# A sandwich block on eight cores: V behind each transposed tile, Wv first and Q later, part of Wo beside the last head, and the LN2 statistics reordered

**Trace summary.** The page is one execution under the profiler, slowest core; times in us unless marked ns, Lnnn a source line. Parts: engine busy times, 40 slices in busy tenths (PEclk is TensorE's granted clock), DMA queues, the critical chain, the costliest instruction groups (busy, mean ns, idle before and its releaser), DMA issues.

```text
span 2299.7 us, 39596 instructions; the slowest of 8 cores (2288.9 to 2299.7 us)
## 1 busy us (share of the span) xinstructions
PE 2212.1 (96%) x14776; PEld 1190.0 (52%) x14776; DVE 1038.8 (45%) x1494; ACT 1318.0 (57%) x1531; POOL 154.5 (7%) x296
## 2 busy tenths in 40 slices
PE   4999999999999999899999999999999999999996
PEld 3676676667766644444444444444444444444443
DVE  5544545455544435644444454444443222322335
ACT  4544444444444432676677766677766665666694
POOL 0000000000000000000000000000000000000011
PEclk9999999999999999999999999999999999999998
DMA  9688777888778563777767677776774444545487
GB/s 248 185 230 260 231 234 232 238 233 229 245 236 243 143 159 113 222 244 257 237 227 245 230 248 247 238 238 226 245 248 155 142 146 129 174 135 169 146 248 255
DMA packets 105148, 489.26 MB, mean 213 GB/s; under 512 B 11720, under 2 KB 11736, under 8 KB 79360
## 3 DMA queue, kind: packets, MB, share of 16 engines
q1 hardware_dynamic: 63360, 331.38, 44.2%
q0 software_dynamic: 41600, 155.34, 24.5%
HBM read 503.45 MB, written 16.78 MB: 226 GB/s over the span
## 4 chain that ended last, share of the span: by engine, by line
PE 92%; DVE 3%; DMA 2%; issue 1%; ACT 1%; DVEq 0%; ACTq 0%; SPq 0%; POOL 0%; POOLq 0%
PE R L1293 38%; PE R L1353 19%; PE R L1122 14%; PE R L1135 10%; PE R L1213 3%; PE R L1248 3%; PE R L1200 3%; DMA x1t<-xs 2%; DVE bst L807 1%; PE R L1147 1%; DMA wq<-WqL 1%; PE R L1220 0%; DVE x L801 0%; DVE x L803 0%; PE R L1104 0%
## 5 line engine op out<-in xcount | busy, mean ns | idle before, releaser
L1293 PE MATMUL R<-h_T,tt 128*128 128x512 bf16 x4032 | 870.8, 379 | 0.0
L1293 PEld LDWEIGHTS R<-h_T,tt 128*128 128x128 bf16 x4032 | 394.3, 98 | 475.1
L990 ACT ACTIVATE strip<-R 128x512 bf16<-128x512 f32 (+3 forms) x384 | 183.0, 489 | 391.8 <-DVE R L671 272.6
L1135 PE MATMUL R<-wv,arena_a 128*128 128x128 bf16 x4096 | 255.5, 220 | 4.7 <-DVE Vb L614 3.7
L1122 PE MATMUL R<-arena_a,wk 128*128 128x512 bf16 x1024 | 247.1, 379 | 3.8 <-DVE Kb L609 2.4
L1135 PEld LDWEIGHTS R<-wv,arena_a 128*128 128x128 bf16 x4096 | 241.3, 98 | 16.5 <-issue 6.1
L1009 ACT ACTIVATE tt<-fs,s_up 128x1024 bf16<-128x1024 f32 x126 | 143.7, 1140 | 137.9 <-PE R L1293 137.9
L765 DVE TENSOR_TENSOR tt<-tt,G_b 128x1024 bf16<-128x1024 bf16 x126 | 87.2, 692 | 174.7 <-ACT G_b L1012 174.7
L765 DVE TENSOR_TENSOR tt<-tt,strip 128x1024 bf16<-128x1024 bf16 x126 | 87.2, 692 | 142.1 <-ACT strip L1012 142.1
L1122 PEld LDWEIGHTS R<-arena_a,wk 128*128 128x128 bf16 x1024 | 97.3, 98 | 99.8 <-issue 5.7
L833 DVE TENSOR_REDUCE absP<-arena_x 128x1 f32<-128x2048 f32 x64 | 145.1, 2278 | 0.0
(11 more groups left out here) (205 smaller groups left out, 2490.2 us busy)
## 6 DMA issues: line engine op xcount, KB each, us to landing
arena_x<-DownR SPq DMA_DIRECT2D x64, 1024.0 KB, 8.4
fs<-UpL SPq DMA_DIRECT2D x126, 512.0 KB, 5.2
fs<-GateL POOLq DMA_DIRECT2D x126, 512.0 KB, 6.8
arena_x<-UpL SPq DMA_DIRECT2D x32, 1024.0 KB, 6.6
arena_x<-GateL SPq DMA_DIRECT2D x32, 1024.0 KB, 7.3
abx<-UpL SPq DMA_DIRECT2D x32, 1024.0 KB, 6.9
abx<-GateL SPq DMA_DIRECT2D x32, 1024.0 KB, 7.4
fs<-DownR SPq DMA_DIRECT2D x64, 512.0 KB, 3.8
```

Source lines behind the costliest of these rows:

```text
L990: s.activation(pst[e % 4][:, 0:nt * 128], bank[e % 3][:, 0:nt * 128], AF.Exp).then_inc(sx, 1)
L1135: ins = t.matmul(bank_of(n)[:, (c % 4) * 128:(c % 4 + 1) * 128], h_Tv[:, dc, c * 128:(c + 1) * 128], wv[h % 2][:, dc * 128:(dc + 1) * 128] ...
L1293: ins = t.matmul(reg[:, t0:t1], w_t[:, dc * 128:(dc + 1) * 128], h2_Tv[:, dc, t0:t1], start=(dc == 0 and t0 % 512 == 0), stop=(dc == DC - ...
```

**Old kernel.**

| what | before |
|---|---|
| median of 3 runs | 2302.17 us |
| the profiled execution, its time | 2301.2 us |
| its span (slowest core) | 2299.7 us |
| spans of the 8 cores | 2288.9 to 2299.7 us |
| TensorE matmul busy | 2212.1 us (96%) |
| ScalarE busy | 1318.0 us (57%) |
| VectorE busy | 1038.8 us (45%) |
| chain that ended last | TensorE 92%, VectorE 3%, DMA 2%, issue 1%, ScalarE 1% |

**Computes.**

```python
def attn(x, Wq, Wk, Wv, Wo):            # HEADS = 16, x: (4, 2048, 2048)
    q, k, v = [(x @ W).reshape(B, T, H, Dh) for W in (Wq, Wk, Wv)]
    scores = jnp.einsum('bthd,bshd->bhts', q, k)
    scores = scores * jnp.tril(jnp.ones((T, T)))
    p = jax.nn.softmax(scores / T ** 0.5, axis=-1)
    out = jnp.einsum('bhts,bshd->bthd', p, v).reshape(B, T, H * Dh)
    return out @ Wo
def ffn(x, W_up, W_gate, W_down):       # 8192 experts' columns, ternary weights
    up   = jnp.einsum('bsd,ed->bse', x, ternary_quant(W_up))
    gate = jnp.einsum('bsd,ed->bse', x, ternary_quant(W_gate))
    return jnp.einsum('bse,de->bsd', jax.nn.silu(up) * gate, ternary_quant(W_down))
x = x + layernorm(attn(layernorm(x), Wq, Wk, Wv, Wo))
x = x + layernorm(ffn(layernorm(x), W_up, W_gate, W_down))
```

**Change tried.** V of tiles 0 to 3 is computed right behind the transposes of each tile instead of behind the fourth. Wv is asked for without waiting for the first tile's statistics, Wk behind those of the second tile (before: the fourth), and Wq behind those of the eighth (before: the seventh). The order of the blocks becomes V0, K0, V1, K1, Q0, V2, Q1, K2, V3, K3. Beside 22 steps of the last head TensorE accumulates heads 0 to 7 of one 512-column block of the first output half for all 8 row tiles; VectorE copies these sums to `attn_half` and later adds the sums of heads 8 to 15 to them, where ScalarE had evacuated the whole. In LN2 both statistics of the next tile and their aggregation stand ahead of the shift of the present tile, and ScalarE copies tile 6 of the transposed rows before the last scale.

```diff
-    for b_ in range(4):
-        for kind_ in "vkq" if b_ < 2 else "vk":
-            for h_ in (0, 1):
-                unit[kind_, h_, b_] = len(unit)
+    for kind_, b_ in (("v", 0), ("k", 0), ("v", 1), ("k", 1), ("q", 0), ("v", 2), ("q", 1), ("k", 2), ("v", 3), ("k", 3)):
+        for h_ in (0, 1):
+            unit[kind_, h_, b_] = len(unit)
...
+    def wo_parts(e):
+        i = e - (NE - NH)
+        return range(i * 2 * QT // (NH - 2), (i + 1) * 2 * QT // (NH - 2)) if 0 <= i < NH - 2 else range(0)
...
         # GpSimd
-            g.wait_ge(l1_mv, 1)
             for h in (0, 1):
                 g.dma_start(out=wv[h], in_=WvR[h]).then_inc(wv_in[h], 16)
-            g.wait_ge(l1_mv, 4)
+            g.wait_ge(l1_mv, 2)
             for h in (0, 1):
                 g.dma_start(out=wk[h], in_=WkL[h]).then_inc(wk_in[h], 16)
-            g.wait_ge(l1_mv, 7)
+            g.wait_ge(l1_mv, 8)
             for h in (0, 1):
                 g.dma_start(out=wq[h], in_=WqL[h]).then_inc(wq_in[h], 16)
...
         # VectorE
+            def copy_o(qk):
+                n = unit["o", qk]
+                v.wait_ge(pj, n + 1)
+                v.tensor_copy(attn_half[:, qk * hD:qk * hD + 512], bank_of(n)).then_inc(ev, 1)
...
+            for i in range(TT):
+                if i in (4, 5):
+                    copy_k(i - 4, 0)
+                elif i in (8, 9):
+                    copy_k(i - 8, 1)
+                elif 10 <= i < 14:
+                    copy_q(i % 2, (i - 10) // 2)
+                elif i >= 14:
+                    copy_k(i - 14, 2)
                 ev1(i)
+                if i + 1 < TT:
+                    nm1(i + 1)
+                if i + 2 < TT:
+                    st1(i + 2)
...
-                qk, db = divmod(u, 2)
-                v.wait_ge(we, u + 1)
-                v.bn_stats(ast[:, qk * 24 + db * 6:qk * 24 + db * 6 + 6],
-                           attn_half[:, u * 512:(u + 1) * 512]).then_inc(a_st, 1)
+                qk, db = u // 2, 1 - u % 2
+                half = attn_half[:, qk * hD + db * 512:qk * hD + (db + 1) * 512]
+                if db == 0:
+                    v.wait_ge(wm, u + 1)
+                    v.tensor_tensor(half, half, bank[u % 4], ALU.add).then_inc(wd, 1)
+                    v.wait_ge(wd, qk + 1)
+                else:
+                    v.wait_ge(we, qk + 1)
+                v.bn_stats(ast[:, qk * 24 + db * 6:qk * 24 + db * 6 + 6], half).then_inc(a_st, 1)
...
-            wo_st(0, 0)
-            for qk in range(QT):
-                wo_st(qk, 1)
+            def wo_mv(qk):
+                for db in (0, 1):
+                    wo_st(qk, db)
                 v.wait_ge(a_st, 2 * QT + 2 * qk + 2)
                 v.bn_aggr(lnm[0][:, 2 * qk:2 * qk + 2], ast[:, qk * 24:qk * 24 + 24]).then_inc(a_mv, 1)
+            wo_mv(0)
+            for qk in range(QT):
...
                 if qk + 1 < QT:
-                    wo_st(qk + 1, 0)
+                    wo_mv(qk + 1)
                 v.wait_ge(b_rs, qk + 1)
...
         # ScalarE
-            for u in range(2 * QT):
+            for u in range(0, 2 * QT, 2):
                 s.wait_ge(wm, u + 1)
-                s.activation(attn_half[:, u * 512:(u + 1) * 512], bank[u % 4], AF.Identity).then_inc(we, 1)
+                s.activation(attn_half[:, u * 512 + 512:u * 512 + 1024], bank[u % 4], AF.Identity).then_inc(we, 1)
...
                 if qk >= 2:
                     copy_h2(qk - 2)
+                if qk == QT - 1:
+                    copy_h2(QT - 2)
                 rs(qk, b_mv, b_ln, b_rs, 1, epsb[:, 0:1])
             norm2(QT - 1)
-            copy_h2(QT - 2)
             signs(1)
...
         # TensorE
             for i in range(4):
                 tr1(i)
-            for i in range(4):
                 tiles_v(i)
-            for b in (0, 1):
-                for j in range(4):
-                    proj("kkqq"[j], j % 2, b, range(DC))
-                    tr1(4 * b + j + 4)
-                for j in range(4):
-                    tiles_v(4 * b + j + 4)
-            for h in (0, 1):
-                proj("k", h, 2, range(DC))
-                tr1(12 + 2 * h)
-                tr1(13 + 2 * h)
+            for j in (0, 1):
+                proj("k", j, 0, range(DC))
+                tr1(4 + j)
+            for i in (4, 5):
+                tiles_v(i)
+            for i in (6, 7):
+                tr1(i)
+                tiles_v(i)
             for j in range(4):
-                tiles_v(12 + j)
+                proj("kkqq"[j], j % 2, 1 - j // 2, range(DC))
+                tr1(8 + j)
+            for i in range(8, 12):
+                tiles_v(i)
+            for j in range(4):
+                proj("qqkk"[j], j % 2, 1 + j // 2, range(DC))
+                tr1(12 + j)
+            for i in range(12, TT):
+                tiles_v(i)
             for h in (0, 1):
                 proj("k", h, 3, range(DC))
...
+            def wo_part(qk, dcs):
+                n = unit["o", qk]
...
+                for dc in dcs:
+                    ins = t.matmul(bank_of(n), outheads[:, dc * TQ + qk * 128:dc * TQ + (qk + 1) * 128],
+                                   wo1[:, dc * hD:dc * hD + 512], start=(dc == 0), stop=(dc == 7))
...
+                for n in wo_parts(e):
+                    wo_part(n // 2, range(4 * (n % 2), 4 * (n % 2) + 4))
                 values(e)
-            turned(H - 1)
...
+            out_proj(0, 0, 1, wo1, 0, range(8))
+            turned(H - 1)
+            t.wait_ge(wo_in[2], 16)
+            t.wait_ge(wo_in[3], 16)
+            out_proj(0, 0, 1, wo1, 0, range(8, DC - 1))
             t.wait_ge(*copied["t", H - 1])
-            for u in range(2 * QT):
+            out_proj(0, 0, 1, wo1, 0, range(DC - 1, DC)).then_inc(wm, 1)
+            for u in range(1, 2 * QT):
                 if u >= 4:
-                    t.wait_ge(we, u - 3)
-                out_proj(0, u // 2, u % 2, wo1, u % 4)
+                    t.wait_ge((we, wd)[u % 2], u // 2 - 1)
+                out_proj(0, u // 2, 1 - u % 2, wo1, u % 4, range(8 * (u % 2), DC)).then_inc(wm, 1)
```

More of the change, by code:

```diff
@@ L268, in build_program @@
     wo_in = [S(f"wo_in{i}") for i in range(8)]
-    wm, we = S("wm"), S("we")
+    wm, we, wd = S("wm"), S("we"), S("wd")
     x2_x, x2_y = [S(f"x2_x{i}") for i in range(4)], [S(f"x2_y{i}") for i in range(4)]
@@ L323, in build_program @@
                 unit[kind_, h_, b_] = len(unit)
+        for n_ in wo_parts(e_):
+            if n_ % 2 == 1:
+                unit["o", n_ // 2] = len(unit)
     unit["t", H - 1] = len(unit)
@@ L631, in _ @@
             st1(1)
-            for i in range(4):
-                ev1(i)
-                nm1(i + 1)
-                st1(i + 2)
-            for b in (0, 1):
-                for j in range(4):
[L638 to L655, removed]
+            for i in range(TT):
[7 more added lines that the diff above has]
+                    copy_k(i - 14, 2)
+                ev1(i)
+                if i + 1 < TT:
+                    nm1(i + 1)
+                if i + 2 < TT:
+                    st1(i + 2)
             v.wait_ge(l1_xn, TT)
@@ L704, in _ @@
                         copy_k(h, b)
+                for n in wo_parts(e):
+                    if n % 2 == 1:
+                        copy_o(n // 2)
                 h, i = divmod(e, NH)
@@ L754, in _ @@
                 parts(wi)
[L755 to L759, removed]
             def add_signs(ec):
@@ L768, in _ @@
             for u in range(2 * QT):
-                qk, db = divmod(u, 2)
-                v.wait_ge(we, u + 1)
-                v.bn_stats(ast[:, qk * 24 + db * 6:qk * 24 + db * 6 + 6],
-                           attn_half[:, u * 512:(u + 1) * 512]).then_inc(a_st, 1)
+                qk, db = u // 2, 1 - u % 2
[7 more added lines that the diff above has]
+                v.bn_stats(ast[:, qk * 24 + db * 6:qk * 24 + db * 6 + 6], half).then_inc(a_st, 1)
+                if u == 1:
+                    v.wait_ge(sp, 1)
+                    means(bank[7][0:1, 0:4], 0, 2)
+                if u == 3:
+                    v.wait_ge(sp, 2)
+                    spread(s_up, bank[6][:, 0:1])
+                    spread(s_gate, bank[6][:, 1:2])
                 if u == 8:
@@ L954, in _ @@
             rs1(1)
-            for i in range(4):
+            for i in range(TT):
                 ev1(i)
[L957 to L961, removed]
-                for h in (0, 1):
-                    copy_v(h, b)
-                for j in range(4):
[L965 to L975, removed]
+                if i + 1 < TT:
+                    xn(i + 1)
+                if i + 2 < TT:
+                    rs1(i + 2)
+                if i in (3, 7, 11):
+                    for h in (0, 1):
+                        copy_v(h, i // 4)
             absum((1,))
@@ L1223, in values @@
                     ins.then_inc(pb, 1)
+            def wo_part(qk, dcs):
+                n = unit["o", qk]
+                if dcs[0] == 0:
+                    free(n)
```

(33 more changed lines are left out.)

**After the run.** The edit saved 1.3% of the run time.

The median fell from 2302.38 us (4 runs) to 2273.97 us (4 runs): the ratio is 0.9874, with a 95% interval of 0.9861 to 0.9888, so 28.4 us less.

A forecast was written before the change was run, and what follows sets the result against it. TensorE, busy 96% of the span, was taken to bound the kernel, so only its idle stretches could be won back. The terms 12 + 5 + 2 + 4 = 23 us gave 2279 us, with 2268 to 2291.

The forecast's parts named there:

- The prediction's first step: Whole kernel: TensorE is busy 96% of the span, so the change can only win back its idle stretches, three where it acts.
- Start: First stage: V, K work fills TensorE's gaps; bounded by 93 us of transfers, it ends near 119 us instead of 131, 12 less.
- Wv at once delays the first tile by perhaps 3 us, most of it hidden: First stage: asking for Wv at once delays the first tile by perhaps 3 us, mostly hidden behind the later transfers.
- Last head: Last head: 64 moved Wo matmuls, some 14 us, fill TensorE's 7.2 us idle; dependencies leave some gaps open, 5 us less.
- LN2 loop: LN2: doing the next statistics first saves about 0.4 us a tile on VectorE, but TensorE caps that: 2 us.
- Tail: End of LN2: with the copy of tile 6 ahead of the last scale, the 4.3 us wait goes: 4 us.
- The strongest way to the other side: Start: Wv delays input tiles, Wq still holds TensorE 11.9 us; start loses 10 us, VectorE adds cost the rest: 2308 us; slower 0.03.

**Why the prediction was right, and where its terms were off.**

The kernel became 28.4 us faster (2302.38 to 2273.97 us); 23 us were forecast, and the time lies in the range given. The cause is the one that was argued: TensorE bounds the kernel, and the change put work into its idle stretches in three places. The largest part, 10 us, is the work of the output projection put beside the last head: with that part alone taken back the kernel took 2283.7 us instead of 2273.9. With the first stage alone taken back it took 2280.6 us, with both LN2 edits taken back 2283.2 us. These three sum to 25.7 us of the 28.4; the rest of 2.7 us is of the size by which runs of one kernel scatter (0.5 to 5 us here), and no run settles it. By TensorE's timelines on eight cores the four stretches give 7.7, 10.1, 3.2 and 7.7 us, 28.7 together, and all the rest of the program +0.2 and -0.2 us. TensorE's idle time in the four fell by 20.1 us. The prediction's first step, that the change can only win back idle time, left out the other 8.6 us, in which the same matmuls took less time.

- *Start, 12 us forecast, 7.7 measured.* The step that failed is the bound: that sixteen input tiles and six weight columns, 93 us of transfers, with over 20 us of work behind them, would set the end of the stage near 119 us. In the trace after, transfers are on the chain that ends last only up to 34.4 us; from 39 us on it is nearly all TensorE's own work. On the slowest core TensorE works 93.9 us in this stage of 124.1 us and is idle for 30.2: for 13.9 until the first tile is normalised, and for 14.5 in six waits of V for ScalarE's copy of a transposed tile. Two of these (6.6 and 2.8 us) come because ScalarE's order has the next tile's scale ahead of the copy, and that tile had landed late. The other four, 1.26 us each, belong to a serial chain of 4.4 us a tile: the copy (1.02 us), the normalisation of the next tile behind it (2.08 us), and that tile's transposes. From 62.8 us on TensorE was full (60.0 of 61.3 us) and could gain nothing more, so the first score came at 122.6 us, before at 130.3. The 93 us were also added up wrongly: they are 23 MB with a weight column at the 1 MB that it has in memory, but the rate of 247 GB/s counts it at the 512 KB that land. With 20 MB the same sum gives 81 us of transfers and an end near 107 us, so two errors partly cancelled, and that the term came as near as it did is luck. What did hold: the wait for Wq (3.6 to 12.5 us on the cores before) went.
- *Wv at once delays the first tile by perhaps 3 us, most of it hidden.* It was the second tile: the first tile's statistics begin as before (7.1 to 9.5 us), the second's at 16.3 to 19.7 us, where it had been 11.9 to 13.5. The Trainium skill, page "DMA: Bandwidth & Descriptors", section "Queues, rings and completion order", states that each transfer engine takes turns between the queues that have work for it; that Wv on its own queue takes time from the input tiles beside it agrees, by these 5 us. The delay was not hidden: through ScalarE's order it holds V of the first tile for 6.6 us, until 22.3 us on the slowest core, where Wv had landed at 15.7 and 20.2. But a later request costs more: with Wv asked for behind the first tile again, the second tile was early, V waited 12 us for Wv, and the first score came 2.6 us later. Whether the copy ahead of the next tile's scale would save some of the 6.6 us was not tried.
- *Last head, 5 us forecast, 10.1 measured.* The mechanism was right, and the idle time won back is near the forecast: from the last projection to the first LN2 transpose TensorE idles 3.1 us instead of 9.2. What the sum left out is the slow clock at the joint behind the head: before, four waits of 0.7 to 1.3 us followed each other there, the granted clock stood at 0.50 (1.2 of 2.4 GHz) from 814.8 to 821.5 us, and the first 32 matmuls of the output projection took 9.29 us where 7.07 is usual. Eight matmuls ahead of the last transposes and seven behind them cover the last two of the waits; with them alone put back the stretch was 2.3 us longer.
- *LN2 loop, 2 us forecast, 3.2 measured.* A tile takes 7.95 us instead of 8.50. The wait that the forecast pointed at, 0.85 us of VectorE ahead of the first normalisation's shift, is still there with 0.73 us; what went is another, of 0.31 us ahead of the second one's shift, which now stands where VectorE waits anyway. TensorE capped the gain, as forecast, but a little higher: its 2.5 us of idle time in the loop went to 0.0.
- *Tail, 4 us forecast, 7.7 measured.* The 4.3 us wait for the copy of tile 6 went (0.5 left), as forecast, but its price is more than its length. With the copy put back TensorE waited 3.66 us and the same 48 matmuls took 2.1 us more, at a mean granted clock of 0.54 and 0.76 in the two stretches in which they ran. The forecast left the clock out. The new order of the statistics adds a little: with both LN2 edits undone the tail was 24.7 us, with the copy alone put back 23.9, with neither 17.4.
- *The strongest way to the other side*, that Wv holds up the tiles and Wq still holds TensorE, came about in its first half only. Wq was asked for at 56.7 us on the slowest core and its first column landed at 69.7 us, but the first Q comes at 73.7 us there, behind K and V of the first eight tiles, so no wait for it is left.

So three of four terms were too low and the start too high, and the misses partly cancelled in the sum. In the last head and the tail, the two terms that were furthest too low, an idle stretch of TensorE was priced by its length alone, and the slower matmuls behind it were not counted.

**What to carry to other kernels.**

Where one engine bounds the kernel, list its idle stretches and put independent work of its own into each; price a stretch as its length plus what the first matmuls behind it take over their usual time, which the timeline shows. A bound by bytes holds only if the trace's chain runs through transfers to the end of the stage: look for the serial chain per tile beside it, here a copy and a normalisation on one engine. Work that needs nothing of the last result, such as the first half of a sum over heads, can fill the joint between two stages. Where an engine's order is fixed, look also at what stands ahead of a copy that others wait for: one late tile held back, through ScalarE's order, the work on the tile before it.

**What the runs showed of the hardware that was not expected.**

Waits of about 1 us were followed by a lower granted clock, but not every time. In the changed kernel the last head begins on every core with waits of 0.58 and 1.05 us. Core 4, then core 5:

```profile
789.57 0.59 PE L1224 MATMUL R<-Vb,strip 128*128 128x129 bf16 x4 [1.05 <-ACT strip L995]
...
790.39 1.91 PE L1243 MATMUL R<-wo,arena_bc 128*128 128x512 bf16 x4
```

```profile
786.10 0.39 PE L1224 MATMUL R<-Vb,strip 128*128 128x129 bf16 x4 [1.05 <-ACT strip L995]
...
786.55 1.03 PE L1243 MATMUL R<-wo,arena_bc 128*128 128x512 bf16 x4
```

On core 4 the granted clock stood at 0.50 (1.2 of 2.4 GHz) from 789.3 to 792.5 us, and four matmuls took 1.91 us; on core 5 it stayed at 1.00, and they took 1.03. Four of the eight cores went the one way and four the other, and the stretch to the first LN2 transpose differs between them by 1.5 to 1.7 us. What decides it, these traces do not show.

With the output projection's part taken from beside the last head, waits of 1.12, 0.72, 1.27 and 1.05 us stood in a row at the head's end, and the 32 matmuls behind them took 9.23 us instead of 7.07. With the gaps inside the last head filled and only the last two waits left (1.27 and 0.9 to 1.3 us), three of eight cores showed no slow matmuls at all and the others 23 or 24 in 6.6 to 7.0 us, where 24 take 5.35.

A request of two weight columns at 2.3 us on one queue left the first input tile on another queue where it was (its statistics begin at 7.1 to 9.5 us) and moved the second by 5 us, from 11.9 to 13.5 us to 16.3 to 19.7. With the request behind the first tile it moved the fourth instead, from 25.9 to 29.3 us to 30.9 to 34.8.
